# Softmax transposes as pairs of 64x128 tiles, both halves of a unit in one group

## What was changed

Each transpose of a 128x128 block becomes two, one for each chunk of queries: 64 partitions of the probabilities by 128 columns, with the 64x64 corner of the identity that lies on the same partitions. The two write to different banks. Both halves of a unit are transposed in one go where only the first half was before, and TensorE adds to a semaphore of its own after the waits of each half. The layout of the transposed tile follows, and the copy and the attention address it accordingly.

```diff
-        softT = sb("softT", [P, PAIRS, ROW_TILES, P])
+        softT = sb("softT", [P, HALVES, 2, HALF_PAIRS, ROW_TILES, CHUNK])
...
-        probsT = scores[:, :, :].rearrange("p c (h q) -> p c h q", q=P)
+        probsT = scores[:, :, :].rearrange("p (f c) (j r q) -> p f c j r q", f=HALVES, r=ROW_TILES, q=CHUNK)
...
+                pe.sem_inc(pe_waited)
                 for pl in range(HALF_PAIRS):
                     for rt in range(ROW_TILES):
-                        t = nc.tensor.transpose(probsT[:, hf * HALF_PAIRS + pl, rt, :],
-                                                soft[l][:, hf, rt, pl].rearrange("p g k -> p (g k)"), ident[:])
+                        for c in range(2):
+                            qs = slice(c * CHUNK, (c + 1) * CHUNK)
+                            t = nc.tensor.transpose(probsT[:, hf, c, pl, rt, :],
+                                                    soft[l][qs, hf, rt, pl].rearrange("p g k -> p (g k)"),
+                                                    ident[qs, qs])
                 t.then_inc(probsT_filled, 1)
...
-                                                      softT[keys, p, rt, c * CHUNK:(c + 1) * CHUNK],
+                                                      softT[keys, p // HALF_PAIRS, c, p % HALF_PAIRS, rt, :],
...
                     if exists(u - 1, UNITS):
-                        transposes(u - 1, 1 - l, 0)
+                        for hf in range(HALVES):
+                            transposes(u - 1, 1 - l, hf)
                     if exists(u + 1, UNITS):
                         for bank in range(2):
                             fill_qk(u + 1, 1 - l, 1, bank)
                         for half in range(HALVES):
                             fill_v(u + 1, 1 - l, half)
-                    if exists(u - 1, UNITS):
-                        transposes(u - 1, 1 - l, 1)
...
-                ps = slice(hf * HALF_PAIRS, (hf + 1) * HALF_PAIRS)
-                nc.scalar.activation(softT[:, ps], probsT[:, ps], ACT.Copy).then_inc(softT_stored, 1)
+                nc.scalar.activation(softT[:, hf], probsT[:, hf], ACT.Copy).then_inc(softT_stored, 1)
```

## What the kernel has to compute

```python
qh, kh, vh = proj(q, Wq, bq), proj(k, Wk, bk), proj(v, Wv, bv)   # (N, nc, 64, 8, 32)
scores = jnp.einsum('bnqhd,bnkhd->bnhqk', qh, kh) * scale
scores = scores + jnp.where(km[:, :, None, None, :] > 0, 0.0, NEG)
attn = jax.nn.softmax(scores, axis=-1)
out = jnp.einsum('bnhqk,bnkhd->bnqhd', attn, vh).reshape(N, T, C)
out = out @ W_out.T + b_out
out = out.transpose(0, 2, 1) * masks
...
out = out + x
mu = jnp.mean(out, axis=2, keepdims=True)
var = jnp.mean(jnp.square(out - mu), axis=2, keepdims=True)
return (out - mu) * jax.lax.rsqrt(var + EPS)
```

## Baseline

| what | value |
|---|---|
| time, median of 3 | 2151.53 us |
| profiled execution, its own time | 2154.45 us |
| its span | 2152.6 us |
| mean granted TensorE clock | 0.987 of full speed |
| TensorE matmuls busy | 2083.7 us, 97% |
| VectorE, ScalarE, GpSimd busy | 1605.8, 1334.4, 1445.7 us |
| share of the transposes (L348) in the chain that ended last | 10% |
| share of TensorE in that chain | 96% |
| mean record of a score matmul (L335, tile 32x64) | 232 ns |

### Profiler output for the unedited kernel

How to read it: one execution, slowest core, us unless ns; L and a number is a source line. 1 busy time by engine, 2 the same in 40 slices (tenths; PEclk the granted TensorE clock), 3 DMA queues, 4 the chain that set the end, 5 groups by cost and what they waited for, 6 DMA issues and landing times.

```text
span 2152.6 us, 99933 instructions
## 1 busy us (share of the span) xinstructions
PE 2083.7 (97%) x42496; PEld 1810.7 (84%) x42496; DVE 1605.8 (75%) x2002; ACT 1334.4 (62%) x1849; POOL 1445.7 (67%) x744
## 2 busy tenths in 40 slices
PE   6899999999999999999999999999999999999993
PEld 5788888888888888888888888888888888888882
DVE  4566877877877877877877877877777777777766
ACT  4455666666666666666666566566566566566554
POOL 4466676676676776676676676676676676776764
PEclk9999999999999999999999999999999999999997
DMA  3232333332432332332342342342343343333323
GB/s 111 63 91 65 101 90 83 112 110 83 110 111 83 108 113 83 107 115 83 105 116 83 104 117 84 102 117 85 102 115 87 102 111 92 102 109 93 103 79 113
DMA packets 246429, 212.29 MB, mean 99 GB/s; under 512 B 48768, under 2 KB 180352, under 8 KB 246400
## 3 DMA queue, kind: packets, MB, share of 16 engines
q1 hardware_dynamic: 246400, 211.88, 34.8%
HBM read 111.16 MB, written 33.55 MB: 67 GB/s over the span
## 4 chain that ended last, share of the span: by engine, by line
PE 96%; DVE 2%; issue 1%; ACT 1%; POOL 0%; DMA 0%; ACTq 0%; DVEq 0%; SPq 0%; POOLq 0%
PE proj L269 51%; PE scores L348 10%; PE scores L335 9%; PE att_ps L269 8%; PE att L269 8%; PE att L368 5%; PE att_ps L368 4%; DVE res L604 0%; DMA res<-w_in_t_dram 0%; DVE stats L611 0%; DVE soft L573 0%; ACT res L469 0%; ACT softT L451 0%; ACT soft L455 0%; DVE top L581 0%
## 5 line engine op out<-in xcount | busy, mean ns | idle before, releaser
L735 POOL TENSOR_TENSOR soft<-soft,top 128x1024 f32<-128x1024 f32 x256 | 487.8, 1905 | 418.7 <-DVE top L581 418.7
L741 POOL TENSOR_TENSOR soft<-soft,inv_total 128x1024 f32<-128x1024 f32 x256 | 483.2, 1907 | 108.0 <-DVE inv_total L589 108.0
L462 ACT ACTIVATE o_hi<-att,bias_in 128x512 fp32r<-128x512 f32 x128 | 88.1, 688 | 562.1 <-PE att_ps L368 562.1
L573 DVE TENSOR_TENSOR soft<-scores,key_neg 128x1024 f32<-128x1024 f32 x256 | 312.3, 1220 | 112.0 <-PE scores L335 101.8
L585 DVE TENSOR_REDUCE total<-soft 128x16 f32<-128x1024 f32 x256 | 311.2, 1216 | 90.4 <-ACT soft L455 90.4
L269 PE MATMUL proj<-ctx_hi,w_in_lo 128*128 128x512 f32 x1024 | 350.6, 424 | 13.8 <-DVE w_in_lo L667 10.8
L269 PE MATMUL proj<-ctx_hi,w_in_hi 128*128 128x512 f32 x1024 | 324.3, 398 | 0.0
L451 ACT ACTIVATE softT<-scores 128x1024 f32<-128x1024 f32 x256 | 260.0, 1016 | 103.4 <-PE scores L348 103.4
L269 PE MATMUL proj<-ctx_lo,w_in_hi 128*128 128x512 f32 x1024 | 323.1, 397 | 0.0
L581 DVE TENSOR_REDUCE top<-soft 128x16 f32<-128x1024 f32 x256 | 312.4, 1220 | 8.7
L596 DVE SCALAR_TENSOR_TENSOR masked_out<-proj,bias_out,mask 128x512 f32<-128x512 f32 x128 | 96.1, 751 | 247.6 <-PE proj L269 247.6
(11 more groups left out here) (55 smaller groups left out, 3996.5 us busy)
## 6 DMA issues: line engine op xcount, KB each, us to landing
v<-v_new SPq DMA_DIRECT2D x512, 128.0 KB, 2.4
ctx_raw<-ctx_dram SPq DMA_DIRECT2D x64, 512.0 KB, 5.8
mask<-mask_dram SPq DMA_DIRECT2D x128, 256.0 KB, 3.4
x_raw<-x_dram SPq DMA_DIRECT2D x64, 512.0 KB, 5.0
out_dram<-res SPq DMA_DIRECT2D x64, 512.0 KB, 2.7
key_mask<-mask_dram SPq DMA_DIRECT2D x128, 64.0 KB, 2.6
res<-w_in_t_dram SPq DMA_DIRECT2D x2, 768.0 KB, 5.8
res<-w_out_t_dram SPq DMA_DIRECT2D x2, 256.0 KB, 4.6
```

Of the source, the lines that this page charges most:

```text
L573: nc.vector.tensor_tensor(soft[l][:, hf].rearrange("p r c g k -> p r (c g k)"), scores[:, :, hf * cols:(hf + 1) * cols], key_neg[:, hf].re ...
L735: nc.gpsimd.tensor_tensor(per_softmax(soft[l][:, hf]), per_softmax(soft[l][:, hf]), top[:, l, hf, :].unsqueeze(2).to_broadcast([P, SOFTMAX ...
L741: nc.gpsimd.tensor_tensor(per_softmax(soft[l][:, hf]), per_softmax(soft[l][:, hf]), inv_total[:, l, hf, :].unsqueeze(2).to_broadcast([P, S ...
```

## Forecast, written ahead of the run

The prediction took TensorE as the bound; overlapping pairs and one change-over fewer would save 0.80 us a unit, 102 us over 128 units, discounted for the weight load to a forecast of 2068 us, range 2038 to 2144.

## Measured

The kernel now needs 2.5% less time.

The changed kernel takes 2095.89 us (median of 4 runs, 2093.15 to 2098.22), the kernel before 2151.66 us beside it: 55.8 us less, a ratio of 0.9745 (95% interval 0.973 to 0.9759).

What follows compares the result with a forecast made beforehand.

Steps and rivals of the forecast that it cites:

- TensorE bounds it, so a gain in the group is a gain in the end: Transposes on TensorE: instructions follow without a gap, so their cost, 228 us in all, is part of the end time.
- Pairs overlap: The two small transposes replacing each large one run at once on upper and lower rows, some 55 ns a pair.
- The rival in which they don't: Small transposes don't overlap: thirty-two at 80 ns give 2264 us, at 60 ns 2182 us; chance of slower 0.14.
- The second half, now transposed earlier, would not have to be waited for: Second half's data needed 6.5 us earlier; last division ended over 7 us ahead of the group, so no new wait.
- The pace of a pair, put at 55 ns by its columns streamed: Within the group of small transposes, columns streamed set the pace: some 55 ns a pair, 102 us less in all.
- the load as the doubt: The transposes' weight load, 128 columns and a 140 ns record, hides only in part: 80 ns a pair, 51 us.
- its case in which the load leaves no gain but the change-over saved: In the transposes, the weight load alone sets the pace, so only the change-over is saved, 13 us.
- The change-over, put at 0.1 us for one group of either kind: Cost of a transpose group between projections beyond its transposes: some 0.1 us of 0.89 us, besides eight times 99 ns.
- its first case: Transpose pairs overlap and columns streamed set the pace: sixteen pairs with one change-over 0.98 us, 102 us less in all.
- its case of 80 ns a pair: The transposes' weight load hides only in part: an estimated 80 ns a pair and 51 us less.

## Afterwards

### Why the prediction was right, and which terms were mis-sized

**The outcome and its main cause.** The time fell from 2151.66 to 2095.89 us, inside the predicted 2038 to 2144, by 56 us where 83 were named. The main cause: two 64x128 transposes on different rows of the array run at once, 62 ns a pair where one 128x128 transpose took 109 ns, and TensorE is the bound (97% busy before and after). For the 16 blocks of a unit that is 0.74 us less, and there are 128 units. Against it stands the change-over, what a group of transposes costs beyond their pace: a group of small tiles between large ones costs 0.36 us of it, 0.32 us more than the two groups of large tiles before together. So 0.42 us a unit, 54 us, remain; with the small tiles in two groups, and so two change-overs a unit, only 9.3 us did. The clock granted to TensorE was 0.987 of full speed in the profiled execution before and 0.989 in the one after; if all the time went by it, that would be some 4 us (an estimate, 0.2% of 2152 us).

**TensorE bounds it, so a gain in the group is a gain in the end: right.** 54 us by the timeline of one unit, 55.8 us by the clock.

**Pairs overlap: right.** The two of a pair start 3 ns apart, and the record of each lasts 226 ns. The rival in which they don't, 2182 to 2264 us, did not occur. The Trainium skill's page "TensorEngine Tiling (Array Packing)", under Gotcha 1, says that different row tiles write to different PSUM banks; the change puts the chunks of a pair into two banks, and the overlap in this trace agrees with that use; no run put both into one bank.

**The second half, now transposed earlier, would not have to be waited for: right.** In the changed kernel the divisions of a unit were over at 1009.49 and their transposes began at 1016.59, 7 us later; waits for another engine ahead of the transposes are 0.2 us in the whole run.

**The pace of a pair, put at 55 ns by its columns streamed: the first mis-sized term.** It is 62 ns, which costs 0.12 us a unit and 15 us in all. The prediction named no row for its 55 ns: they are half of the 109 ns at which large transposes follow each other, and not half of the 99 ns that it read for them. What holds the pair at 62 ns goes with the 128 columns loaded: with 48 in place of 64 columns streamed, the pair stayed at 62 ns (2094.91 us); with 96 in place of 128 columns loaded, and so 96 partitions of PSUM filled, it fell to 55 ns (2085.72 us). The prediction had named the load as the doubt and priced it at 80 ns; that was too much, as was its case in which the load leaves no gain but the change-over saved, 13 us. The Trainium skill's page "TensorE: Matmul & The Clock Gate", under LDWEIGHTS, gives a load as its columns over 1.2 in ns, whatever the rows. That would be an estimated 107 ns for 128 columns. The traces differ, and they decide: on each of the two halves of the rows such a load starts every 62 ns, so here a load holds up the next one by no more than that. On the rows the trace agrees: a load's record is 141 ns with 128 rows and 139 ns with 64.

**The change-over, put at 0.1 us for one group of either kind: the larger mis-sized term, and the step that failed.** The prediction split the 0.89 us of a group of eight large transposes into eight times 99 ns and 0.1 us of change-over, and took the same 0.1 us for small tiles. The starts of the records show 109 ns eight times and only 0.02 us of change-over for large tiles; small tiles cost 0.36 us. Two runs show it. With both halves in one group and the tiles left at 128x128, the kernel took 2147.73 us, 2.5 us less than the kernel before, where 0.1 us a group would have saved 13 us. With the small tiles alone, in two groups, it took 2141.01 us, 9.3 us less; going on to one group brought another 45 us, 0.35 us a unit for one change-over saved. So the 0.1 us in the sum of the changed group should have been 0.36 us, which costs the forecast 0.26 us a unit, 33 us. Together with the pace, 102 - 15 - 33 = 54 us: the 102 us that the prediction named for its first case, before any discount, come down to about what was measured.

**What was luck.** The prediction took 83 us and not 102 because the load might not hide. By the figures above the pace costs the forecast 15 us and the change-over, which it had no doubt about, 33 us. The range held all the same. And its case of 80 ns a pair, 51 us less, lies close to the 56 us measured only because two errors cancel: sixteen times 80 ns and 0.1 us are 1.38 us a unit, sixteen times 62.5 ns and 0.36 us are 1.36 us.

**What makes the change-over.** Not the addition to the semaphore by itself, which came with the small tiles: put alone into the grouped large transposes, it left them at 2149.89 us against 2147.73 us, and their first load still ran ahead. The kernel before loads the first transposes' weights 0.23 us ahead of their matmul, beneath the last projection; the changed kernel starts that load with the matmul, after the loader idled 0.37 us. One small group costs 0.34 us more change-over than one large group, and by the starts in the two timelines this lies at both ends of it: 0.09 us ahead of it (0.57 against 0.48 us from the last pair of projections to the first transpose), 0.05 us in its first pairs (0.17 us for two pairs, where two take 0.125 us), and some 0.18 us behind it (the next projection starts 0.16 us after the last pair, 0.10 us beyond the pair's pace, and before it started 0.03 us after the last transpose, 0.08 us short of the pace); the pair of projections behind adds 0.02 us.

The trace of the kernel before already held the same sign at another change of shape, where the scores, small tiles as well (32x64), follow projections of 128x128. From the last pair of projections at 1005.75 to the first score at 1006.30 are 0.55 us, where a pair takes 0.46 to 0.48, and the loader stood for 0.36 us (timelines of TensorE and of its weight loads):

```profile
1005.75 0.62 PE L269 MATMUL proj<-o_hi,w_out_hi 128*128 128x512 f32 x2
1006.30 0.34 PEld L335 LDWEIGHTS scores<-k,q 32*64 32x64 f32 x30 [0.36 <-issue]
```

Both places have that addition to the semaphore too, and no run has small tiles without it. So the traces show the late load and the cost where the shape changes; the reason stays open.

### What to carry to other kernels

Small tiles pay by how many stand in a row: take the pace of a pair and the change-over as two terms, here 62 ns in place of 109 ns for each transpose against 0.36 us in place of 0.02 for each group. So a group of eight gained 0.05 us, and one of sixteen in place of two of eight 0.42 us; by these numbers I estimate that a group of seven only breaks even (0.34 / 0.047). Read both from starts of instructions well inside a group, not from its first start to its neighbour's, or one term is booked as the other. When a change has two parts, ask whether one removes the fixed cost that the other brings: here 2.5 and 9.3 us alone became 56 us together.

### What the runs showed of the hardware that was not expected

At the entry into a group of small tiles behind large ones the first weight load doesn't run ahead (0.37 us idle, where the large tiles' first load was 0.23 us early), and such a group costs 0.34 to 0.36 us beyond its pace, where one of large tiles costs 0.02 us. A pair of small transposes goes every 62 ns with 128 columns loaded, whether 64 or 48 are streamed, and every 55 to 56 ns with 96 loaded. A single 128x128 transpose goes every 109 ns whether 128 or 96 columns are loaded.
